# Deeper buffers in the top-1 expert stages, and the silu stages' first routing weights fetched by themselves

### What is the reference?

```python
def _L0_ffn_ref(x, router_w, router_b, expert_w, expert_b):          # top-1, 8 experts of 128x128
    logits = jnp.einsum('bsd,ed->bse', x, router_w) + router_b
    probs = jax.nn.softmax(logits, axis=-1)
    weights = jnp.max(probs, axis=-1)
    top1 = jnp.argmax(probs, axis=-1)
    y_all = jnp.einsum('bsd,eod->bseo', x, expert_w) + expert_b
    y = jnp.take_along_axis(y_all, top1[:, :, None, None], axis=2)[:, :, 0, :]
    return y * weights[:, :, None]

def _L1_ffn_ref(x, rw1, rb1, rw2, rb2, we1, be1, we2, be2):           # silu, top-2 of 8, hidden 512
    ...
    logits = jax.nn.silu(xt @ rw1 + rb1) @ rw2 + rb2
    ...
    h = jax.nn.silu(jnp.einsum('nd,edh->enh', xt, we1) + be1[:, None, :])
    eo = jnp.einsum('enh,ehd->end', h, we2) + be2[:, None, :]
    y = xt + jnp.einsum('ne,end->nd', w, eo)
    ...
x = x + 0.5 * _L0_ffn_ref(_layernorm(x, axis=-1), ...)
x = x + _L0_attn_ref(_layernorm(x, axis=-1), ...)
x = x + 0.5 * _L0_ffn_ref(_layernorm(x, axis=-1), ...)
x = x + 0.5 * _L1_ffn_ref(_layernorm(x, axis=-1), ...)
x = x + _L1_attn_ref(_layernorm(x, axis=-1), ...)
x = x + 0.5 * _L1_ffn_ref(_layernorm(x, axis=-1), ...)
x = x + 0.5 * _L2_ffn_ref(_layernorm(x, axis=-1), ...)
...
```

### What does the change do?

In a top-1 stage there are now three spread banks and three `scaled` buffers, numbered over all 32 experts of the stage. TensorE spreads and VectorE scales two experts ahead of the product, also over the borders of blocks, and two sum banks alternate by block; the add of block n to `x` comes after the first scaled input of expert 2 of block n+1. Some router steps move by one expert. The silu stages store and fetch the routing weights of their first block at their own start, behind the stage's loads, where before the top-1 stage and the attention stage did that. Where the linear stage (L2) follows a silu stage, that silu stage runs L2's first norm and router earlier among its last eight experts.

```diff
-        scaled = st("scaled", [P, 2, TB])
+        scaled = st("scaled", [P, 3, TB])
...
-        bank_y = k.bank[4]
+        spread_to = [k.bank[2], k.bank[3], k.bank[6]]
+        bank_y = [k.bank[4], k.bank[7]]
+        EXPERTS = NB * E
...
-        def first_weights(sp):
-            ahead.sp_keep(sp)
-            ahead.sp_bring(sp)
-
-        load_meanwhile(k, block, loads, first_weights if ahead else None)
+        load_meanwhile(k, block, loads)
...
-                elif step == 6:
+                elif step == 5:
                     route.pe_turn_back(pe, n)
...
-            def put_weights(n, e):
-                pe.wait_ge(scale.sem, scale.at(n * E + e - 2))
+            def put_weights(m):
+                n, e = m // E, m % E
+                if m > 2:
+                    pe.wait_ge(scale.sem, scale.at(m - 3))
                 if e == 0:
                     pe.wait_ge(route.rows_ready.sem, route.rows_ready.at(n))
...
-                if e == 0:
-                    put_weights(n, 0)
-                    pe.wait_ge(x_done.sem, x_done.at(n - 1))
-                if e < E - 1:
-                    put_weights(n, e + 1)
-                pe.wait_ge(scale.sem, scale.at(n * E + e))
-                pe.matmul(bank_y[:, :], w["expert_w"][:, e, :], scaled[:, e % 2, :],
+                m = n * E + e
+                for ready in (0, 1, 2) if m == 0 else (m + 2,):
+                    if ready < EXPERTS:
+                        put_weights(ready)
+                pe.wait_ge(scale.sem, scale.at(m))
+                if e == 0 and n > 1:
+                    pe.wait_ge(x_done.sem, x_done.at(n - 2))
+                pe.matmul(bank_y[n % 2], w["expert_w"][:, e, :], scaled[:, m % 3, :],
                           start=(e == 0), stop=False).then_inc(used.sem, 1)
...
         @block.scalar
-                if step == 1:
+                if step == 0:
                     route.act_logits_out(act, n)
-                elif step == 3:
+                elif step == 2:
                     route.act_exp(act, n)
-                elif step == 6:
+                elif step == 5:
                     route.act_rows(act, n)
...
         @block.vector
-                if step == 2:
+                if step == 1:
                     route.dve_choose(dve, n)
...
+            def scale_input(m):
+                n = m // E
+                dve.wait_ge(spread.sem, spread.at(m))
+                if m > 2:
+                    dve.wait_ge(used.sem, used.at(m - 3))
+                dve.tensor_tensor(scaled[:, m % 3, :], xn[:, n * TB:(n + 1) * TB], spread_to[m % 3],
+                                  ALU.mult).then_inc(scale.sem, 1)
+
             def expert(n, e):
                 if e == E:
-                    return add_to_x(n)
-                dve.wait_ge(spread.sem, spread.at(n * E + e))
-                dve.wait_ge(used.sem, used.at(n * E + e - 2))
-                dve.tensor_tensor(scaled[:, e % 2, :], xn[:, bass.ts(n, TB)], k.bank[2 + e % 2][:, :],
-                                  ALU.mult).then_inc(scale.sem, 1)
+                    if n == NB - 1:
+                        add_to_x(n)
+                    return
+                m = n * E + e
+                for ready in (0, 1, 2) if m == 0 else (m + 2,):
+                    if ready < EXPERTS:
+                        scale_input(ready)
+                if e == 0 and n > 0:
+                    add_to_x(n - 1)
...
 def top2_silu_ffn
             for n in range(NB):
-                if n > 0:
-                    weights.keep(sp, route, "route", n)
-                for pair in range(2 if n == 0 else 0, 4):
+                weights.keep(sp, route, "route", n)
+                for pair in range(4):
...
-            if ahead:
+            if ahead and ahead.stage == "L2":
                 ahead.sp_keep(sp)
...
+                if not nxt and ahead and ahead.stage == "L2":
+                    ahead.pe(pe, {1: "variance", 2: "spread", 3: "by_token"}.get(e))
...
-                    ahead.pe(pe, ("centre", "variance", "spread", "logits", "by_token", None, "turn", None)[e])
+                    ahead.pe(pe, {0: "centre", 2: "logits", 4: "turn"}.get(e))
...
-                    ahead.act(act, ("square", "deviation", None, "logits", None, "exp", "rows", None)[e])
+                    ahead.act(act, {0: "square", 1: "deviation", 2: "logits", 3: "exp", 4: "rows"}.get(e))
...
-                    ahead.dve(dve, (None, "invert", "norm", None, "choose", "weigh", None, None)[e])
+                    ahead.dve(dve, {0: "invert", 1: "norm", 2: "choose", 3: "weigh"}.get(e))
...
 the attention stage, SyncE queue at its end
-                if ahead:
-                    ahead.sp_keep(sp)
                 deal_sums(STEPS - 1)
-                if ahead:
-                    sp.wait_ge(row_scores.sem, row_scores.at(PAIRS_OF * STEPS - 1))
-                    ahead.sp_bring(sp)
                 spread_inverse(STEPS - 1)
```

More of the change, by code:

```diff
@@ L604, in norm_step @@
                     norm.pe_spread(pe, n)
-            def put_weights(n, e):
-                pe.wait_ge(scale.sem, scale.at(n * E + e - 2))
+            def put_weights(m):
+                n, e = m // E, m % E
+                if m > 2:
+                    pe.wait_ge(scale.sem, scale.at(m - 3))
                 if e == 0:
                     pe.wait_ge(route.rows_ready.sem, route.rows_ready.at(n))
-                pe.matmul(k.bank[2 + e % 2][:, :], k.selector[E][:, e, :], rows[:, bass.ts(n, TB)],
+                pe.matmul(spread_to[m % 3], k.selector[E][:, e, :], rows[:, n * TB:(n + 1) * TB],
                           start=True, stop=True).then_inc(spread.sem, 1)
@@ L626, in expert @@
                     for part in range(3):
-                        mm = pe.matmul(bank_y[:, :], k.expert_b_parts[:, part, :], rows[:, bass.ts(n, TB)],
+                        mm = pe.matmul(bank_y[n % 2], k.expert_b_parts[:, part, :], rows[:, bass.ts(n, TB)],
                                        start=False, stop=(part == 2))
@@ L634, in route_after @@
             def route_after(step):
-                ahead.pe(pe, {0: 'hidden', 1: 'logits', 2: 'by_token', 7: 'turn'}.get(step))
+                ahead.pe(pe, {0: 'hidden', 1: 'logits', 2: 'by_token', 6: 'turn'}.get(step))
             def first(n, step):
@@ L671, in route_after @@
             def route_after(step):
-                ahead.act(act, {0: 'hidden', 1: 'logits', 4: 'exp', 7: 'rows'}.get(step))
+                ahead.act(act, {0: 'hidden', 1: 'logits', 3: 'exp', 6: 'rows'}.get(step))
             two_ahead(act, lambda n, e: None, E, route_step, norm_step, begun=begun,
@@ L701, in add_to_x @@
                 xb = k.x[:, bass.ts(n, TB)]
-                dve.scalar_tensor_tensor(xb, bank_y[:, :], 0.5, xb, ALU.mult, ALU.add).then_inc(x_done.sem, 1)
+                dve.scalar_tensor_tensor(xb, bank_y[n % 2], 0.5, xb, ALU.mult, ALU.add).then_inc(x_done.sem, 1)
             def norm_after(step):
@@ L707, in route_after @@
             def route_after(step):
-                ahead.dve(dve, {3: 'choose', 5: 'weigh'}.get(step))
+                ahead.dve(dve, {2: 'choose', 4: 'weigh'}.get(step))
             two_ahead(dve, expert, E, route_step, norm_step, begun=begun, between=(lambda: opening.dve(dve)) if opening else None,
```

### What does the profiler show before the change?

How to read it: one execution, slowest core, us unless ns; L and a number is a source line. 1 busy time by engine, 2 the same in 40 slices (tenths; PEclk the granted TensorE clock), 3 DMA queues, 4 the chain that set the end, 5 groups by cost and what they waited for, 6 DMA issues and landing times. The chain is left out here.

```text
span 3042.2 us, 35934 instructions
## 1 busy us (share of the span) xinstructions
PE 2779.0 (91%) x12273; PEld 1223.3 (40%) x12368; DVE 1712.1 (56%) x2790; ACT 1234.7 (41%) x2200; POOL 377.2 (12%) x406
## 2 busy tenths in 40 slices
PE   6886999997899889999999979999999979999888
PEld 2344666664344322222222214444444454444333
DVE  4576888884322388888888812223332443333555
ACT  2451111113345448888888865441110041111243
POOL 0223556550000320000000000000000000000000
PEclk9897999999999979999999989999999989999999
DMA  2133222211001022011110002103121111220000
GB/s 81 53 106 118 94 93 89 80 34 66 28 29 48 23 71 38 13 26 26 20 30 3 3 27 114 35 28 118 63 67 45 56 57 56 84 84 28 28 1 14
DMA packets 73274, 158.31 MB, mean 52 GB/s; under 512 B 12756, under 2 KB 44372, under 8 KB 70100
## 3 DMA queue, kind: packets, MB, share of 16 engines
q1 hardware_dynamic: 73132, 156.50, 16.6%
HBM read 137.40 MB, written 18.74 MB: 51 GB/s over the span
## 5 line engine op out<-in xcount | busy, mean ns | idle before, releaser
L2234 DVE TENSOR_REDUCE big<-psum 128x2 f32<-128x1024 f32 x512 | 603.5, 1220 | 77.4 <-PE psum L2063 73.5
L2196 ACT ACTIVATE probs<-psum 128x512 f32<-128x512 f32 x1024 | 553.1, 599 | 139.3 <-PE psum L2084 127.8
L2084 PE MATMUL psum<-big,k_ops 128*128 128x512 bf16 x945 | 295.3, 387 | 11.7 <-ACT probs L2196 6.8
L784 PE MATMUL psum<-xn,big 128*128 128x512 f32 x512 | 238.6, 606 | 12.1 <-ACT probs L842 7.1
L994 PE MATMUL psum<-big 128*128 128x512 f32 x512 | 233.4, 607 | 12.7 <-DVE big L1125 12.7
L881 DVE SCALAR_TENSOR_TENSOR weighted<-psum,big 128x512 f32<-128x512 f32 x64 | 48.0, 750 | 323.7 <-PE psum L793 323.7
L793 PE MATMUL psum<-probs,big 128*128 128x512 f32 x512 | 229.8, 592 | 0.0
L1019 PE MATMUL psum<-probs,big 128*128 128x512 f32 x512 | 222.0, 594 | 4.6 <-issue 3.6
L1008 PE MATMUL psum<-big 128*128 128x512 f32 x512 | 224.5, 594 | 0.0
L2084 PEld LDWEIGHTS psum<-big,k_ops 128*128 128x128 bf16 x1024 | 81.4, 97 | 336.2 <-ACT probs L2196 260.9
L842 ACT ACTIVATE probs<-psum,big 128x512 f32<-128x512 f32 x256 | 171.8, 687 | 85.2 <-PE psum L784 79.4
(11 more groups left out here) (441 smaller groups left out, 3482.1 us busy)
## 6 DMA issues: line engine op xcount, KB each, us to landing
big<-row_store SPq DMA_DIRECT2D x128, 512.0 KB, 4.2
big<-step_rows SPq DMA_DIRECT2D x16, 1024.0 KB, 4.5
qkv_chunks<-big SPq DMA_DIRECT2D x48, 256.0 KB, 2.3
big<-qkv_chunks SPq DMA_DIRECT2D x16, 768.0 KB, 4.4
big<-since_rows SPq DMA_DIRECT2D x32, 256.0 KB, 5.4
big<-in_L SPq DMA_DIRECT2D x1, 6224.0 KB, 17.4
big<-in_L SPq DMA_DIRECT2D x1, 4197.0 KB, 12.9
big<-q_parts SPq DMA_DIRECT2D x27, 128.0 KB
```

The lines of the kernel that those rows point to most:

```text
L784: pe.matmul(k.bank[3 + m % 3][:, :], w["we1"][:, e, c, :], xn[:, bass.ts(n, TB)], start=True, stop=True).then_inc(pre.sem, 1)
L2084: pe.matmul(k.bank[2 + m % 3][:, :], k_ops[:, g % 2, h, kt * P:(kt + 1) * P], q_ops[:, g % 2, i % QB, h, :], start=True, stop=True).then_i ...
L2196: act.activation(probs[:, kt % 2, h, :], k.bank[2 + m % 3][:, :], ACT.Exp, scale=SCALE).then_inc(expd.sem, 1)
L2234: dve.tensor_reduce(into, k.row_pair[hp].rearrange("p (h t) -> p h t", h=2), AX.X, ALU.max).then_inc(row_max.sem, 1)
```

### How long did it take before?

| What | us |
|---|---|
| time before, median of three (range) | 3042.17 (3036.88 to 3045.19) |
| the profiled execution's own time / its span | 3043.97 / 3042.2 |
| TensorE busy over the span | 2779.0 (91%) |
| VectorE busy over the span | 1712.1 (56%) |
| first top-1 stage: first `scaled` to last add to `x` | about 30 to 97 |
| second top-1 stage | about 710 to 786 |
| second silu stage: start of its first product | 1823.54 |
| load of 6224 KB issued at 1823.50, issue to landing | 17.4 |
| last attention step: store of `inverse_rows` (1812.44) to the fetch behind it (1816.39) | 3.95 |
| the same in the step before (1771.25 to 1772.68) | 1.43 |

### What did the forecast say?

In top-1 stages neither engine was taken as full: TensorE and VectorE wait for each other. Terms 29 - 5 + 3 + 2.5 - 4 gave about 25 us saved, so 3017 us was predicted, between 3006 and 3029.

### Faster or slower?

Faster: a run takes 1.3% less time than it did.

The new kernel took 3001.51 us (3000.01 to 3005.02, four runs); the kernel before took 3043.45 us beside it (3036.88 to 3045.19). The ratio is 0.9868, with a 95% interval of 0.985 to 0.9885: faster by 1.3%. The profiled execution has a span of 2999.7 us, 42.5 us less than before. In the rows of the new kernel the spreads are L609, the add to `x` is L714, the silu products are L795 and L804, and the first use of the routing weights is L894; VectorE's scaling and the expert's product kept their lines.

A forecast was written before the change was run, and what follows sets the result against it.

The forecast's parts named there:

- 29 us on the blocks of the top-1 stages: Top-1 stages: 4.5 us saved in each of five middle blocks, 3 us in two others, 1 us in the last.
- 1.5 us net for the borders of the silu stages: Silu-stage borders: 3 us gained at the first, 2.5 us at the attention's end, 4 us lost in the second stage.
- the clock step: Top-1 stages: 5 us taken off the gain, since a denser TensorE may be granted less clock.
- TensorE and VectorE wait for each other because nothing is in hand: Top-1 stage: TensorE waits 13.3 us, VectorE 13.1 us; two buffers cover one expert only, so VectorE's router or norm steps stop products.
- A middle block of 15.5 us: Top-1 stages: a middle block falls from 20.0 to some 15.5 us with two inputs in hand and no border wait.
- TensorE's wait for the inverted deviation: Middle top-1 block: about 2 us remain, as weighing and inversion still lie in one row on VectorE.
- VectorE's instructions of a block: Middle top-1 block: they come to about the same as TensorE's work, about 12 us.
- 3 us at the first border: Start of the first silu stage: of 3.95 us after TensorE's last work, about 3 us, the store and fetch, go.
- 2.5 us at the attention's end: Attention's end: two fetches no longer delay the inverse rows, 3.95 against 1.43 us, so about 2.5 us go.
- 4 us lost in the second silu stage: Second silu stage: store and fetch queue behind a 17.4 us load; blocked VectorE holds up the norm's spread, about 4 us lost.
- Under 1 us at the linear stage: Linear stage: earlier norm and router give under 1 us, since its third pair of weights is fetched as before.

### Why the prediction had the direction right and the size wrong

**Main cause.** Of the 42.5 us between the two profiled spans, 33.2 us lie inside the two top-1 stages (142.1 us before, 109.0 after, each from the first scaled input to the last add). TensorE's time not busy in them fell from 29.5 to 12.7 us, and its busy time, for the same products, from 112.7 to 96.3 us. Two things of about the same size did it. One is that VectorE scales an expert's input ahead of the router or norm work of the step: put alone into the kernel before, with its two buffers, that order saved 14.7 us in the stages. The other is everything else in the stage: the new kernel with two buffers and the old order, which keeps the second sum bank, the moved router steps and the spreads across block borders, saved 15.0 us. The rest overlaps with these. Taken out of the new kernel, the second sum bank cost 10.6 us (one execution), the moved router steps 7.0 us and the third buffer 6.3 us; the order together with the third buffer cost 18.2 us, so the order by itself 11.9 us. No single part carries the gain, and the parts' prices depend on what else is there. Whether the order or the second sum bank is the larger part is not shown: each of these prices rests on one profiled execution, the second bank and the moved steps were never put alone into the kernel before, and the clock moved single blocks by 1.6 us under one order of instructions.

**The clock is in most of these numbers.** Before, the granted clock averaged 0.90 or 0.91 in six of the eight blocks; after a wait of 2.41 us a pair of product records took 1.69 and the next 1.91 us, where 1.02 to 1.13 us is usual. The granted clock read 0.50 there (742 to 744 us): TensorE ran at its lower level of 1.2 GHz. The new kernel shows 1.00 in all eight, although the first pair of its first stage took 2.08 us at that reading, as it did before (2.07 us). When the same idle stretch of the kernel before was filled with ten needless products, the wait for VectorE stayed (3.75 us between the same two scaled inputs), but the clock read 1.00 and the two stages took 7.9 us less. The Trainium skill (TensorE: Matmul & The Clock Gate, the section "HAM oscillation — how this bites in real kernels") describes a kernel in which each wait sends TensorE back to half rate. The trace here agrees in part: the clock fell behind some waits, such as one of 2.41 us (0.91 over its block), and not behind others, such as one of 2.40 us (1.00).

**The step that failed.** The prediction put 29 us on the blocks of the top-1 stages, took 5 us off because a denser TensorE might be granted less clock, and added 1.5 us net for the borders of the silu stages: 25.5 us, where the spans differ by 42.5. What failed is the clock step. No run shows the 5 us; the denser kernel was granted more clock, 1.00 in place of 0.91, and filling one idle stretch a block raised the clock to 1.00 and gave 7.9 us, with VectorE's wait unchanged. The other 12 us are terms that were too small or absent: 4.2 us in the blocks, 3.0 us at the start of the first stage, 3.6 us at the borders and the linear stage, and 1.2 us elsewhere.

Point by point:

- *TensorE and VectorE wait for each other because nothing is in hand: right.* TensorE's wait for scaled inputs fell from 13.3 to 2.5 us in the second stage. The reason given, that two buffers cover one expert only, was wrong for a middle block: with two buffers and the new order it still took 14.62 us. The order in which VectorE fills them was the fault. In the last block of the second stage, with its longer routing, the third buffer did count (12.26 us with it, 14.82 without).
- *A middle block of 15.5 us: too long.* It took 14.33 us. TensorE's wait for the inverted deviation was put at 2 us and measured 1.07 us. VectorE's instructions of a block were put at about 12 us, where its rows before show 9.95 us busy. The block terms gave 29 us, and the stages gave 33.2 us.
- *5 us taken off for a lower clock: the wrong sign, and the largest single error.* The timeline before already showed the opposite within one block: the slow products stood right behind the longest wait. The 29 us were reckoned with products at their undisturbed 1.07 us, so they held the clock's gain already, and nothing was to be taken off.
- *The start of the first stage was left out.* The first scaled input came at 27.01 instead of 30.01 us, since the moved steps also shorten the run-up that no expert's work covers. With all of them but the turn back of the routing rows put back, it came at 28.82 us.
- *3 us at the first border: right.* The lead grew by 3.0 us; TensorE's wait there is 1.05 instead of 3.95 us.
- *2.5 us at the attention's end: right.* The lead grew from 42.6 to 45.2 us, as the store and fetch of the inverse rows stand 1.41 us apart instead of 3.95.
- *4 us lost in the second silu stage, where the first routing weights queue behind a load and hold up VectorE: the mechanism right, the size a little smaller.* The lead fell by 3.1 us. The store of the routing weights was issued at 1779.23 us, behind a 6224 KB load and a 384 KB one, and its fetch only at 1797.37, after a wait of 16.5 us for the store. The first products of that stage were slow for longer than before (clock 0.50 up to 1784 us, where before they were back at 1.00 some 3.5 us into the stage), but that is not the loss: with two buffers and the old order of scaling in the new kernel, the silu stage is the same and its products were faster, and still VectorE waited 22.43 us for the weights and TensorE 2.73 us for the norm. The Trainium skill (DMA: Bandwidth & Descriptors, "Queues, rings and completion order") says that a DMA engine consumes the descriptors of a ring in order. These 18 us agree with it; no run put the pair on another queue.
- *Under 1 us at the linear stage, for its earlier norm and router: too little.* It gave 2.6 us. Its first input followed the last add by 1.1 us instead of 2.9, since its weights were there, and another 0.8 us were gained by the norm's variance 12 us on.

In sum: about 36.2 us from the top-1 stages with their run-up, against 24 predicted; 5.1 us from the four borders, against 1.5 in the sum and under 2.5 with the linear stage. What is left, 1.2 us, is the gain of the first silu stage behind its border: its first products ran at a clock of 0.50 before and at 1.00 now (first 2.3 us), and the lead grew from 39.7 to 40.9 us by its last add. The stages that the change does not touch gained and lost some 2 us each. Of the 33.2 us, an estimate gives 8 to 10 to the clock: 7.9 us is what filling the idle stretch gave, and six blocks that lose 1.6 us each, as one block did under one order of instructions, make 9.6. The rest is waits, and products that follow each other without a gap.

### What carries over to other kernels?

Count what is in hand while the producing engine does something else: buffers are of no use if the engine's own order puts the next input behind the interruption, and moving one instruction ahead of it can give what a third buffer does not (a middle block went from 19.80 to 16.75 us by the order alone, and from 14.62 to 14.33 by the third buffer). A wait on TensorE costs its length and what the clock loses after it, and how much differs from block to block, so read the granted clock block by block before taking "denser" to mean "slower". A small store and fetch put behind a large load on the same queue waits for the load; it belongs where nothing large stands ahead of it.

### What did the runs show of the hardware that was not expected?

The granted clock fell to 0.50 inside blocks, behind short waits, and it did not follow the length of the wait alone. In the kernel before, a wait of 2.40 us left one block at 1.00, and waits of 2.41 us went with blocks at 0.91; a block with waits of 1.53 and 1.46 us also showed 0.90. With one input in hand alone, two blocks with the same longest wait of 1.59 us showed 1.00 and 0.91 and took 16.75 and 18.33 us, so the clock moved a block by about 1.6 us under the same order of instructions. With the old router steps in the new kernel, waits of 0.84 and 1.07 us went with a block at 0.90 in the first stage and with one at 1.00 in the second. What decides it between such blocks was not found.
